# Relational convolutions: the root weights are loaded, scaled and split in earlier stages

**Trace summary.** One profiled execution on the slowest core, in us unless ns is written; L12 is line 12 of the kernel. 1 busy time (PEld: TensorE's weight loads), 2 busy tenths in 40 slices (PEclk: granted clock), 3 DMA queues, 4 the chain that ended last, 5 costly groups with the idle time before them and its releaser, 6 DMA issues. The chain is left out here.

```text
span 5039.0 us, 80358 instructions
## 1 busy us (share of the span) xinstructions
PE 4213.8 (84%) x30415; PEld 3114.4 (62%) x30415; DVE 2414.0 (48%) x4456; ACT 1277.2 (25%) x2773; POOL 516.8 (10%) x724
## 2 busy tenths in 40 slices
PE   4775399999999399999999797888568828879998
PEld 4775255555555255555555686787458717767777
DVE  7664533333333433333333445539842472347774
ACT  2332211111111111111111221138611421117773
POOL 4663000000000000000000000000100030012220
PEclk9887599999999699999999899889789967989999
DMA  1334411111110211111110111414332231422312
GB/s 40 83 88 127 136 46 53 53 51 52 51 51 22 79 46 54 54 51 53 50 51 22 51 38 57 147 63 139 115 107 71 65 109 59 135 63 65 85 44 85
DMA packets 339375, 354.10 MB, mean 70 GB/s; under 512 B 165717, under 2 KB 287767, under 8 KB 338882
## 3 DMA queue, kind: packets, MB, share of 16 engines
q1 hardware_dynamic: 206478, 262.20, 17.9%
q0 software_dynamic: 10528, 52.71, 3.2%
q10 hardware_dynamic: 122004, 34.01, 3.0%
HBM read 271.30 MB, written 77.41 MB: 69 GB/s over the span
## 5 line engine op out<-in xcount | busy, mean ns | idle before, releaser
L819 PE MATMUL rgcn_sums<-rgcn_counts,x_part 128*128 128x512 f16 (+1 forms) x5760 | 1022.3, 339 | 6.1 <-issue 6.1
L819 PEld LDWEIGHTS rgcn_sums<-rgcn_counts,x_part 128*128 128x128 f16 x5760 | 560.9, 98 | 459.3 <-issue 8.4
L791 PE MATMUL rgcn_prod<-rgcn_w_hi,rgcn_m_hi 128*128 128x384 f16 x2160 | 707.1, 327 | 22.8 <-issue 14.3
L791 PE MATMUL rgcn_prod<-rgcn_w_lo,rgcn_m_hi 128*128 128x384 f16 x2160 | 707.0, 327 | 0.0
L791 PE MATMUL rgcn_prod<-rgcn_w_hi,rgcn_m_lo 128*128 128x384 f16 x2160 | 707.0, 327 | 0.0
L849 ACT ACTIVATE rgcn_m_hi<-rgcn_mean 128x512 f16<-128x512 f32 (+1 forms) x324 | 172.7, 551 | 1774.0 <-DVE rgcn_mean L883 1632.6
L894 DVE SCALAR_TENSOR_TENSOR rows<-rgcn_prod,rgcn_unscale,rows 128x384 f32<-128x384 f32 x360 | 221.9, 617 | 576.7 <-PE rgcn_prod L791 576.7
L883 DVE TENSOR_TENSOR rgcn_mean<-rgcn_sums,rgcn_inv 128x512 f32<-128x512 f32 (+1 forms) x288 | 161.0, 586 | 672.1 <-PE rgcn_sums L819 662.1
L204 PE MATMUL adj_acc<-adj_hot_column,adj_hot_source 128*128 128x144 f16 x4000 | 305.3, 237 | 99.4 <-ACT adj_count L360 77.3
L204 PEld LDWEIGHTS adj_acc<-adj_hot_column,adj_hot_source 128*128 128x128 f16 x4000 | 287.6, 104 | 102.9 <-issue 92.1
L791 PEld LDWEIGHTS rgcn_prod<-rgcn_w_hi,rgcn_m_hi 128*128 128x128 f16 x2160 | 212.1, 98 | 165.7 <-issue 17.0
(11 more groups left out here) (381 smaller groups left out, 7923.4 us busy)
## 6 DMA issues: line engine op xcount, KB each, us to landing
rgcn_counts<-edge_counts SPq DMA_DIRECT2D x320, 128.0 KB, 2.1
rgcn_w_raw<-L_gnn_W POOLq DMA_DIRECT2D x16, 2304.0 KB, 9.6
edge_counts<-adj_stage ACTq DMA_DIRECT2D x80, 320.0 KB
agg_counts<-all_counts SPq DMA_DIRECT2D x80, 256.0 KB, 2.6
res_none<-no_edge SPq DMA_DIRECT2D x20, 640.0 KB, 4.5
agg_counts<-all_counts SPq DMA_DIRECT2D x90, 128.0 KB, 2.1
experts_raw<-L_ffn_W SPq DMA_DIRECT2D x8, 1152.0 KB, 5.7
rgcn_counts<-edge_counts SPq DMA_DIRECT2D x160, 56.5 KB, 1.8
```

The lines of the kernel that those rows point to most:

```text
L791: last = pe.matmul(prod[h][:, 0:HD], a[k][:, f, at], b[w_k][:, f, half(h)], start=f == 0 and b is w_hi and a is m_hi, stop=f == KB - 1 and ...
L819: last = pe.matmul(sums[f][:, 0:width(c)], part[:, s, f * P:(f + 1) * P], counts[:, s % CS, 0:width(c)], start=s == 0 and part is x_hi, st ...
```

**Old kernel.**

| what | value |
| --- | --- |
| median of three runs | 5047.85 us (5046.53 to 5052.14) |
| the profiled execution's own time | 5040.68 us |
| its span in the trace | 5039.0 us, granted TensorE clock 0.917 of full |
| TensorE (PE) busy | 4213.8 us, 84% |
| VectorE (DVE) busy | 2414.0 us, 48% |
| ScalarE (ACT) busy | 1277.2 us, 25% |
| GpSimd (POOL) busy | 516.8 us, 10% |
| self-loop phase | about 481 to 531 us of the span |
| layer 1 | about 566 to 1654 us |
| layer 2 | from about 1690 us |

**Reference program.**

```python
def _rgcn_conv(x, src, dst, etype, W, root, b):
    num_nodes = x.shape[0]
    num_rel = W.shape[0]
    x_src = x[src]
    seg = dst * num_rel + etype
    sums = jax.ops.segment_sum(x_src, seg, num_segments=num_nodes * num_rel)
    cnt = jax.ops.segment_sum(jnp.ones((src.shape[0],), dtype=x.dtype), seg, num_segments=num_nodes * num_rel)
    mean = sums / jnp.maximum(cnt, 1.0)[:, None]
    mean = mean.reshape(num_nodes, num_rel, -1)
    out = jnp.einsum('nri,rio->no', mean, W)
    return out + x @ root + b
...
h = _rgcn_conv(x, src, dst, edge_type, W1, root1, b1)
h = jax.nn.relu(h)
out = _rgcn_conv(h, src, dst, edge_type, W2, root2, b2)
```

**Change tried.** The two pairs of half-weight buffers, the raw buffer and the two powers now belong to the outer scope (`ready`) and live from the self-loop phase to the end of layer 2. The root weights of layer 1 are loaded, measured, scaled and split inside the self-loop phase: load at its start on the SyncE queue, maximum and round trip at tile 4, scale at tile 8, high half at tile 9, low half at the end. The root weights of layer 2 go the same way at the end of layer 1, around its last four adds. A layer no longer makes its root weights at its start; it only computes the factor that undoes the scale. The parameter `k0` says which of the two buffers holds the root weights (0 in layer 1, 1 in layer 2), and the buffer indices and counts of the waits are shifted to match. The diff is cut: those shifts are left out. `power_below` is four small VectorE operations.

```diff
-        w_hi = [ph.sb(f"w_hi{k}", [P, KB, D], F16) for k in range(2)]
-        w_lo = [ph.sb(f"w_lo{k}", [P, KB, D], F16) for k in range(2)]
-        w_raw = ph.sb("w_raw", [P, KB, D])
+        w_hi, w_lo, w_raw, powers = ready
         most, most_row = ph.sb("most", [P, 1]), ph.sb("most_row", [P, P])
-        top, power = ph.sb("top", [P, 1]), ph.sb("power", [P, 1])
+        top = ph.sb("top", [P, 1])
...
-                weight_block(root, 0)
-                relations(pool, body)
+                planes = relations(pool, body)
+                if next_root is not None:
+                    pool.wait_ge(w_lo_made, planes + 2)
+                    pool.nop(nofuse=True)
+                    pool.wait_ge(begun, 1)
+                    pool.dma_start(w_raw[:, :, :], next_root.rearrange("(k p) n -> p k n", p=P)).then_inc(w_in, 16)
...
-                share_most(0)
-                first_parts(0, 0, 0)
-                weight(0, 0)
-                for c in range(1, NC):
...
+                planes = relations(act, body)
+                if next_root is not None:
+                    share_most(planes)
+                    weight(planes, (k0 + 1 + R) % 2)
...
-                find_most(0)
+                v.tensor_scalar(unscale[k0][:, :], powers[:, k0:k0 + 1], x_unscale[:, 0:1], 1.0 / F16_TOP, ALU.mult,
+                                ALU.mult).then_inc(first_unscale, 1)
                 means(0, 0, 0, (0, 1, 2, 3, 4, 5), None)
-                make_scale(0, 0)
-                weight(0, 0)
+                v.wait_ge(first_unscale, 1)
                 v.wait_ge(base_in, 48 if base[0] is not None else 16)
                 for t in range(NT):
                     if base[0] is not None:
...
+                if next_root is not None:
+                    find_most(planes)
                 for i in range(2 * CHUNKS[-1][1]):
-                    add(planes, NC - 1, i, R % 2)
+                    add(planes, NC - 1, i, (k0 + R) % 2)
+                    if i == 1 and next_root is not None:
+                        make_scale(planes, (k0 + 1 + R) % 2)
+                    if i == 2 and next_root is not None:
+                        weight(planes, (k0 + 1 + R) % 2)
...
+                sp.dma_start(w_raw[:, :, :], root.rearrange("(k p) n -> p k n", p=P)).then_inc(root_in, 16)
...
+                    if t == 4:
+                        v.wait_ge(root_in, 16)
+                        v.tensor_reduce(most[:, :], w_raw[:, :, :].rearrange("p k n -> p (k n)"), AXX, ALU.max,
+                                        apply_absolute_value=True).then_inc(most_made, 1)
+                    if t == 8:
+                        v.wait_ge(most_in, 16)
+                        v.tensor_reduce(top[:, :], most_row[:, :], AXX, ALU.max).then_inc(scaling, 1)
+                        v.wait_ge(scaling, 1)
+                        power_below(v, scaling, 1, top[:, :], powers[:, 0:1], scale[:, :])
...
+                v.wait_ge(w_hi_made, 1)
+                v.scalar_tensor_tensor(out=w_lo[0][:, :, :], in0=w_raw[:, :, :], scalar=scale[:, 0:1],
+                                       in1=w_hi[0][:, :, :], op0=ALU.mult, op1=ALU.subtract)
...
+                    if t == 4:
+                        act.wait_ge(most_made, 1)
+                        act.dma_start(most_dram.rearrange("(p o) -> p o", o=1), most[:, :]).then_inc(most_out, 16)
+                        act.wait_ge(most_out, 16)
+                        act.dma_start(most_row[:, :], most_dram.partition_broadcast(P)).then_inc(most_in, 16)
+                    if t == 9:
+                        act.wait_ge(scaling, 5)
+                        act.activation(w_hi[0][:, :, :], w_raw[:, :, :], ACT.Copy, scale=scale[:, 0:1])\
+                            .then_inc(w_hi_made, 1)
...
-        loops_phase(nc, ident, ctot_dram, no_edge_dram)
-
         rows_ctx = ExitStack()
         rows = sb(rows_ctx, "rows", [P, NT, D])
         with ExitStack() as parts:
+            ready = ([sb(parts, f"w_hi{k}", [P, KB, D], F16) for k in range(2)],
+                     [sb(parts, f"w_lo{k}", [P, KB, D], F16) for k in range(2)],
+                     sb(parts, "w_raw", [P, KB, D]), sb(parts, "w_powers", [P, 2]))
+            loops_phase(nc, ident, ctot_dram, no_edge_dram, a["L0_gnn_root1"], ready, most_dram)
             t_hi, t_lo = (sb(parts, f"x_part{k}", [P, NT, D], F16) for k in range(2))
             norm_phase(nc, "norm1", rows, ident, tokens=(t_hi, t_lo), load=a["x"])
-            rgcn_phase(nc, "rgcn1", t_hi, t_lo, x_unscale, rows, a["L0_gnn_W1"], a["L0_gnn_root1"], c_dram, inv_dram,
-                       most_dram, ident_h, flag, pool_loads[0:3], (None, a["L0_gnn_b1"]))
+            rgcn_phase(nc, "rgcn1", t_hi, t_lo, x_unscale, rows, a["L0_gnn_W1"], ready, 0, a["L0_gnn_root2"],
+                       c_dram, inv_dram, most_dram, ident_h, flag, pool_loads[0:3], (None, a["L0_gnn_b1"]))
             relu_phase(nc, "relu", rows, t_hi, t_lo, most_dram, x_scale, x_unscale)
-            rgcn_phase(nc, "rgcn2", t_hi, t_lo, x_unscale, rows, a["L0_gnn_W2"], a["L0_gnn_root2"], c_dram, inv_dram,
-                       most_dram, ident_h, flag, pool_loads[4:7], (a["x"], a["L0_gnn_b2"]))
+            rgcn_phase(nc, "rgcn2", t_hi, t_lo, x_unscale, rows, a["L0_gnn_W2"], ready, 1, None,
+                       c_dram, inv_dram, most_dram, ident_h, flag, pool_loads[4:7], (a["x"], a["L0_gnn_b2"]))
```

More of the change, by code:

```diff
@@ L664, in power_below, with rgcn_phase @@
     v.wait_ge(sem, at + 4)
-def rgcn_phase(nc, name, x_hi, x_lo, x_unscale, out, w, root, c_dram, inv_dram, most_dram, ident_h, flag, pool_loads,
-               base):
+def rgcn_phase(nc, name, x_hi, x_lo, x_unscale, out, w, ready, k0, next_root, c_dram, inv_dram, most_dram, ident_h, flag,
+               pool_loads, base):
     with Phase(nc, name) as ph:
@@ L696, in rgcn_phase @@
             "w_hi_made", "w_lo_made", "multiplied", "added", "begun"))
+        first_unscale = ph.sem("first_unscale")
         most_made, most_out, most_in, scale_s = (ph.sem(x) for x in ("most_made", "most_out", "most_in", "scale_made"))
@@ L748, in _, with weight_block @@
             def _(pool):
-                def weight_block(source, n):
-                    pool.wait_ge(w_lo_made, n + 1)
+                def weight_block(source, q):
+                    pool.wait_ge(w_lo_made, q + 2)
                     pool.wait_ge(begun, 1)
@@ L764, in body @@
                 def body(r, m, u):
-                    weight_block(w[bass.ds(r, 1), :, :].rearrange("a k n -> (a k) n"), m + 1)
+                    weight_block(w[bass.ds(r, 1), :, :].rearrange("a k n -> (a k) n"), m)
                     inverse_row(r, m, 0, u)
@@ L768, in body @@
                     inverse_row(r, m, 2, u)
-                pool.memset(seed[:, 0:1], 0.0).then_inc(w_lo_made, 1)
+                pool.memset(seed[:, 0:1], 0.0).then_inc(w_lo_made, 2)
                 pool.memset(seed[:, 1:2], 0.0).then_inc(counts_used, CS)
                 pool.memset(seed[:, 2:3], 0.0).then_inc(begun, 1)
-                weight_block(root, 0)
-                relations(pool, body)
+                planes = relations(pool, body)
[4 more added lines that the diff above has]
+                    pool.dma_start(w_raw[:, :, :], next_root.rearrange("(k p) n -> p k n", p=P)).then_inc(w_in, 16)
             @block.tensor
@@ L807, in _ @@
                     if c:
-                        products_of(0, c - 1, (c - 1) % 2, 0)
+                        products_of(0, c - 1, (c - 1) % 2, k0)
                 def body(r, m, u):
@@ L825, in body, with share_most, weight @@
                                 last.then_inc(counts_used, 1)
-                        products_of(m + 1 if c else m, (c - 1) % NC, (u + c) % 2, (u + 1) % 2 if c else u)
+                        products_of(m + 1 if c else m, (c - 1) % NC, (u + c) % 2, (k0 + u + (1 if c else 0)) % 2)
                 planes = relations(pe, body)
-                products_of(planes, NC - 1, (R + NC - 1) % 2, R % 2)
+                products_of(planes, NC - 1, (R + NC - 1) % 2, (k0 + R) % 2)
             @block.scalar
             def _(act):
-                def share_most(n):
-                    act.wait_ge(most_made, n + 1)
+                def share_most(q):
+                    act.wait_ge(most_made, q + 1)
                     act.dma_start(most_dram.rearrange("(p o) -> p o", o=1), most[:, :]).then_inc(most_out, 16)
-                    act.wait_ge(most_out, n * 16 + 16)
+                    act.wait_ge(most_out, q * 16 + 16)
                     act.dma_start(most_row[:, :], most_dram.partition_broadcast(P)).then_inc(most_in, 16)
-                def weight(n, k):
-                    act.wait_ge(scale_s, n * SMALL + SMALL)
+                def weight(q, k):
+                    act.wait_ge(scale_s, q * SMALL + SMALL)
                     act.activation(w_hi[k][:, :, :], w_raw[:, :, :], ACT.Copy, scale=scale[:, 0:1])\
@@ L850, in first_parts @@
                             .then_inc(m_hi_made, 1)
```

(48 more changed lines are left out.)

**Forecast.** The prediction took VectorE, working on root weights in program order, as the bound at both layer starts. Its terms, 31.5 + 25 - 17 - 13.5 = 26 us, took 5047.85 to 5022 us, range 5012 to 5037.

**Outcome.** The edit saved 0.53% of the run time.

| | before | after |
| --- | --- | --- |
| median | 5051.24 us | 5022.1 us (5020.2 to 5026.23, 5 runs) |
| ratio | | 0.9947, 95% interval 0.9932 to 0.9961 |
| profiled span | 5039.0 us | 5019.6 us |
| granted TensorE clock | 0.917 | 0.922 |

A forecast was written before the change was run, and what follows sets the result against it.

The forecast's parts named there:

- four terms: Whole kernel: 31.5 and 25 us gained at the two layer starts, 17 and 13.5 us paid at layer 1's end and self-loop.
- Start of layer 1: At layer 1's start, 34.6 us of root-weight waits and work on VectorE goes, for a net gain of 31.5 us.
- the first sums: At layer 1's start, what is left begins about 1 us later, when these sums are there.
- TensorE's products following less early: At layer 1's start, TensorE's products follow about 2 us less early, reducing the gain.
- Start of layer 2: At layer 2's start, 38.4 us of root items go, but x, estimated at 1713, sets the adds; 25 us gain stays.
- The rival in which x lands only at 1737: Layer 2 gains nothing and round trips among self-loop stores cost 12 us more: 5059 us; slower had chance 0.04.
- End of layer 1: After the last chunk-1 add, the root chain puts the last add near 1671 in place of 1654: 17 us more.
- adds 2 and 3 standing behind the round trip and the low half: At layer 1's end, add 2 waits behind the round trip, add 3 behind the low half; stage 17 us longer.
- Self-loop stage: In the self-loop stage, root load 8 us, ScalarE's round-trip wait 2 and high half 3.5 add 13.5 us.
- The load ahead of the first tile: In the self-loop stage, the root load, 9.6 us when alone, goes before the first tile and costs 8 us.
- The high half: In the self-loop stage, ScalarE's high half before the last tile adds 3.5 us.
- ScalarE's wait for its round trip: In the self-loop stage, ScalarE waiting on the DRAM round trip of the root's maximum adds 2 us.

**Why the prediction was right in its time, and where its steps failed.**

The forecast was 5022 us, 26 us off, from four terms. Measured were 5022.1 us, 29 us off by the medians and 27 by the ratio, and in the two traces 26.5 us off in the four stages.

**Main cause.** Both layers began with a serial chain for their root weights: load, maximum, a round trip through DRAM to share it, scale, high half, low half. Little ran beside it: in layer 1 VectorE sat idle for 23.4 of the 34.6 us that it cost there (waits of 11.37, 7.71 and 4.29 us). With the chain made earlier, the first root add comes 18.4 us after layer 1's first operation in place of 52.1 us, and the root part of the layer is 33.6 us shorter; layer 2's is 26.4 us shorter. That it was the chain and not the order of VectorE's queue is shown on the kernel before: with the first chunk's means ahead of the root's maximum only 4.1 and 3.8 us went at the two starts. Of the 60 us, 33.5 us were paid back where the chain was put: 16.8 us in the self-loop stage, 16.7 us at the end of layer 1.

**The terms are separate.** With layer 1's half of the change alone the kernel took 0.9967 of its time, with layer 2's half alone 0.9981; the product is 0.9948, and the whole change measured 0.9947. In each of the two the stages of the other half kept their old lengths within 1 us.

**Start of layer 1: forecast 31.5 us, measured 33.6.** The waits and the work on VectorE's timeline added up to 34.6 us. The forecast took off 1 us for the first sums and 2 us for TensorE's products following less early; only the first of the two showed.

**Start of layer 2: forecast 25 us, measured 26.4.** The forecast set the load of x as the new bound, landing at 1713 after sharing the queues; VectorE began the adds of x at 1713.12, after a wait of 12.08 us. The layer itself began 1.3 us later than before, so counted from there x was in 1.2 us sooner than forecast, and the match of the two clock times is luck. Sharing is shown: with the first relation weights asked for after x, the wait was 5.90 us and the first add came 6.2 us earlier. The rival in which x lands only at 1737 and layer 2 gains nothing is refuted by the same line.

**End of layer 1: forecast 17 us longer, measured 16.7, but the reason given was wrong.** The prediction put it on adds 2 and 3 standing behind the round trip and the low half. With all four adds ahead of the scale, the stage stayed at 30.9 us against 31.0. What sets it is the chain itself, which must be whole before the stage may end and which starts only after the last add of the second chunk. That start is a place in VectorE's program and not a wait: the raw weights, asked for at 1554.62 us, landed 9.7 us later, some 63 us before the maximum began at 1627.75. No run moved the chain forward. The sum came out because the prediction counted that same chain.

**Self-loop stage: forecast 13.5 us longer, measured 16.8; this step failed.** The load ahead of the first tile cost 5.8 us where 8 were forecast: the stretch in which it ran moved 416 to 426 GB/s. The high half cost 3.1 us where 3.5 were forecast. The term of 2 us for "ScalarE's wait for its round trip" was mis-sized and of another kind: 6.9 us went there and 1.2 us more in the four tiles behind it, and giving the round trip to idle GpSimd left the stage at 68.1 us, with ScalarE now 10.87 us behind the store of an earlier tile. It is the store of 128 x 4 bytes that slows the transfers around it. Left out of the changed kernel, with VectorE's maximum and the load back still in place, the stage fell by 8.2 us to 59.6, which is about 8.5 us above the kernel before, close to the 8.9 us of the load and the high half. Put alone into the kernel before, from an engine that was idle, the store raised the stage by 5.5 us, from 51.1 to 56.5, and for 6 us the DMA engines moved 91 GB/s in place of 273 at the same busy share.

The errors (2.1 and 1.4 us too little gain, 0.3 us too much cost, 3.3 us too little cost) cancel to half a microsecond. The agreement with the median to 0.1 us is chance: the forecast took its 26 us off a median of 5047.85 us, the runs beside the changed kernel gave 5051.24, and the interval of the gain is 20 to 34 us.

**What stays open.** Why the small store does this was not tried, by its size per row or by its target. Nor is it shown why it cost 8.2 us in one kernel and 5.5 in the other, when the same stage scatters by 1 to 2 us between traces. The Trainium skill, "DMA: Bandwidth & Descriptors", section "Specifications", says that for transfers of under 512 bytes the DMA engine reads, modifies and writes; the runs show a slowdown that fits a costly small write but cannot tell this mechanism from another.

**What to carry to other kernels.**

Work taken off a stage's start by making it earlier is paid for where it lands: price the whole chain there against what is left of that stage, and do not look for the cost at the instruction that happens to stand behind it, since a stage barrier makes the last link the end. When work is moved among large transfers, count what its small transfers do to them, and look at bandwidth beside the DMA engines' busy share: here the share stayed near 1 while the rate fell to a third. When a wait is removed, ask which load is next in line; here it was x, and a load that nobody needed for over 60 us took bandwidth from it, 6.2 us worth at the first add. When a chain sets the end of a stage, look for what holds its first link: here its input had been there for 63 us.

**What the runs showed of the hardware.**

A store of 4 bytes from each of 128 partitions to DRAM landed 7.8 us after its issue where next to nothing else moved (relu of the kernel before; 6.9 to 8.6 us over the traces of all ten kernels), and 11.2 to 13.1 us after it among large loads and stores. The queue view of the first case, from 1665 to 1673 us:

```profile
largest<-relu_column SPq DMA_DIRECT2D x1, 0.5 KB, 7.8
```

The Trainium skill, "DMA: Bandwidth & Descriptors", section "Anatomy of one DMA", gives a transfer issued by GpSimd a fixed part of about 2 us, most of it the receipt of the last write; the quiet store above came from SyncE and took 7.8 us, and the two that GpSimd issued took 12.1 and 13.1 us among large transfers, so for such a store the measurement decides. And such a store is not only slow itself: among tile loads and stores it took the whole core's DMA rate from 273 to 91 GB/s for about 6 us.
